# 1x1 convolutions in sixteen 32x32 tiles with turned strips, a 3x3 convolution in sixteen tiles without copies, and smaller changes up to the ending

**Profiler page.** One profiled execution on the slowest core, in us unless ns is written; L12 is line 12 of the kernel. 1 busy time (PEld: TensorE's weight loads), 2 busy tenths in 40 slices (PEclk: granted clock), 3 DMA queues, 4 the chain that ended last, 5 costly groups with the idle time before them and its releaser, 6 DMA issues.

```text
span 303.0 us, 5636 instructions
## 1 busy us (share of the span) xinstructions
PE 265.1 (87%) x2354; PEld 171.2 (56%) x2354; DVE 180.2 (59%) x354; ACT 135.4 (45%) x272; POOL 35.5 (12%) x29
## 2 busy tenths in 40 slices
PE   8899499999999999998969899999998799678960
PEld 7585133497756768887314499423876465332520
DVE  1779638645667665477105533347667767876974
ACT  2750212548572203352101422579557976453343
POOL 9950010000000000300300000000000000002334
PEclk9999989999999999999969995579999999877995
DMA  7349930000000000000890000000000000000003
GB/s 268 144 124 189 247 152 3 0 3 0 0 2 0 0 2 2 2 0 3 200 244 12 2 0 2 0 3 2 0 2 2 0 2 1 2 0 2 0 2 156
DMA packets 3888, 13.48 MB, mean 44 GB/s; under 512 B 956, under 2 KB 1212, under 8 KB 3596
## 3 DMA queue, kind: packets, MB, share of 16 engines
q1 hardware_dynamic: 3480, 12.02, 13.9%
q0 software_dynamic: 384, 1.11, 1.4%
HBM read 5.06 MB, written 1.18 MB: 21 GB/s over the span
## 4 chain that ended last, share of the span: by engine, by line
PE 62%; DVE 13%; ACT 10%; SPq 7%; issue 3%; DMA 3%; POOL 1%; POOLq 0%; DVEq 0%; ACTq 0%
PE ps L491 5%; SPq L327 5%; PE ps L412 5%; PE ps L691 5%; PE ps L675 4%; PE ps L778 3%; PE ps L707 3%; PE ps L735 2%; PE ps L721 2%; ACT row_boxes L1388 2%; PE ps L828 2%; PE ps L866 2%; PE ps L808 2%; PE ps L821 2%; PE ps L612 2%
## 5 line engine op out<-in xcount | busy, mean ns | idle before, releaser
L412 PE MATMUL ps<-pack 128*128 128x128 f32 x264 | 34.0, 280 | 0.6 <-DVE arena L1022 0.6
L412 PEld LDWEIGHTS ps<-pack 128*128 128x128 f32 x264 | 31.2, 192 | 3.4 <-issue 1.9
L491 PE MATMUL ps<-arena,folded 128*32 128x384 f32 x288 | 25.8, 508 | 4.7 <-DMA arena<-arena 4.7
L399 POOL TENSOR_TENSOR arena<-arena,bufs 128x288 f32<-128x288 f32 x8 | 6.4, 794 | 138.9 <-ACT bufs L1403 138.9
L1388 ACT ACTIVATE row_boxes<-ps 128x768 f32<-128x768 f32 (+1 forms) x21 | 18.6, 904 | 2.1 <-PE ps L821 1.0
L491 PEld LDWEIGHTS ps<-arena,folded 128*32 128x32 f32 x288 | 9.4, 113 | 17.6 <-issue 13.1
L1345 ACT ACTIVATE arena<-ps 50x256 f32<-50x256 f32 x16 | 6.0, 376 | 24.8 <-PE ps L658 24.7
L675 PE MATMUL ps<-arena,pack 128*32 128x500 f32 x96 | 13.4, 700 | 3.6 <-DMA arena<-col_boxes 3.6
L1274 ACT ACTIVATE arena<-arena,pack 128x384 f32<-128x384 f32 x6 | 4.2, 708 | 26.1 <-DVE arena L970 26.1
L1115 DVE TENSOR_SCALAR arena<-ps,pack 128x500 f32<-128x500 f32 x5 | 4.0, 798 | 18.5 <-PE ps L675 12.3
L1385 ACT ACTIVATE arena<-ps 128x768 f32<-128x768 f32 (+1 forms) x10 | 9.0, 897 | 12.9 <-PE ps L828 10.2
(11 more groups left out here) (246 smaller groups left out, 555.2 us busy)
## 6 DMA issues: line engine op xcount, KB each, us to landing
arena<-arena SPq DMA_DIRECT2D x12, 200.0 KB, 4.3
arena<-col_boxes SPq DMA_DIRECT2D x18, 130.0 KB, 4.0
pack<-pack_dram SPq DMA_DIRECT2D x1, 1637.0 KB, 7.7
x_in<-x SPq DMA_DIRECT2D x2, 576.0 KB, 4.9
out<-arena SPq DMA_DIRECT2D x3, 384.0 KB, 2.3
pack<-pack_dram SPq DMA_DIRECT2D x1, 1057.0 KB, 8.3
arena<-arena SPq DMA_DIRECT2D x9, 100.0 KB, 2.2
arena<-col_boxes POOLq DMA_DIRECT2D x6, 130.0 KB, 4.6
```

The costliest lines, as they stand in the source:

```text
L412: pe.matmul(ps[:, at, 0:P], operand, operand, start=True, stop=True)
L491: ins = pe.matmul(ps[C * b:C * (b + 1), at, 0:W], CW[:, g, kx, :], src[:, :, kx:kx + HW], start=(kx == 0), stop=(kx == 2), skip_group_chec ...
```

**Timings so far.**

- time, median of 3: 303.95 us (302.71 to 304.85)
- the profiled execution: time, span: 304.91 us, 303.0 us
- TensorE matmul busy: 265.1 us, 87%
- VectorE, ScalarE, GpSimd busy: 180.2, 135.4, 35.5 us
- chain that ended last: PE 62%, DVE 13%, ACT 10%, SP's queue 7%, issue 3%, DMA 3%
- ScalarE from PSUM, 128x288 and 128x768: 500 and 904 ns
- VectorE scalar_tensor_tensor from PSUM, 128x288 and 128x768: 505 and 1073 ns
- VectorE tensor_tensor from PSUM, 128x288: 450 ns
- VectorE reciprocal 128x288, four in layer 0: 1950 ns each
- matmul of a 128x128 weight with 288 columns: two records, about 0.48 us together

**Reference program.**

```
# layer 0
x = gelu(layer_norm_channels(conv1x1(inp)))
cnn, attn_in = split(x)                       # 16 and 16 channels
cnn  = gelu(depthwise3x3(cnn));  attn = channel_attention(attn_in, gate(mean(cnn)))
cnn  = sigmoid(conv1x1(gelu(conv1x1(attn)))) * conv1x1(cnn)
y    = gelu(conv1x1(concat(cnn, attn))) + inp
x1, x2 = split(conv1x1(layer_norm_channels(y)));  x = conv1x1(x1 * x2) + y
# layer 1
x = relu(x + batch_norm(box_filters(relu(batch_norm(conv1x1(x))))))
# layer 2
z = conv3x3(x, padding 2) + biases            # 50x50
x = down2(leaky_relu(up2(z)))                 # separable filters of 12 taps along rows and columns
# layer 3
q, k, v = split(conv1x1(group_norm(x)));  q, k = elu(q) + 1, elu(k) + 1   # 4 heads of 32
o = q (k^T v) / (q . sum(k) + 1e-6)
out = group_norm(conv1x1(o)) + x
```

**Change tried.** Four strips of the four images form a 4x4 square. The input is laid out by the host with the strips on the four partition groups of 32 and the images along the free axis, and each 1x1 convolution is issued as sixteen 32x32 tiles that turn this square (to images on the partition groups and strips along the free axis, and back). Eight strips make two such calls, each of which fills four PSUM banks, and the evictions take two or four strips at once. The variance of all strips goes to one bank, with one square root and one reciprocal for each layer norm; ScalarE squares straight from PSUM. The residual of F2 is added by identity tiles on TensorE, and its eviction is shared by VectorE and ScalarE. The 3x3 convolution reads the padded image in sixteen tiles (4 images by 4 row phases) for each of nine taps, in two parts of 8 and 5 row groups, and the DMAs of copies fall away; transposes and their evictions start after both parts. The interpolation along columns takes both image pairs as one 128-row stationary operand against a weight of twice the width. Keys and queries are issued in tiles of 32 output partitions; transposes of the normalised pixels all come behind the first unit, and the sums start at the fifth unit instead of the seventh. The output projection and its statistics lag by two strips and three instead of one and two; the last scaling and residual are one VectorE instruction a chunk, with the bias added by ScalarE.

```diff
-        def image_pair(half, pair):
-
-            return ZT[64 * half:64 * half + ZS, :].rearrange("p (k m) -> p k m", m=32)[:, :, pair]
+        def image_quad(m):
+
+            return ZT.rearrange("p (k m) -> p k m", m=32)[:, :, m]
...
-            for part, chunks in enumerate((4, CH)):
-                sp.wait_ge(xp_ready, chunks)
-                for b in range(B - 1):
-                    stack2(sp, stack2_in[part], part, b)
-            sp.wait_ge(x3_ready, NS)
+            sp.wait_ge(x3_v, 2)
+            sp.wait_ge(x3_a, 2)
...
-            def variance(group, half, at):
-
-                pe.wait_ge(ln_sq, NS * group + 4 * (half + 1))
+            def variance(group):
+
+                for half in range(2):
+                    pe.wait_ge(ln_sq, 4 * group + 2 * half + 2)
+                    for j in range(4):
+                        ins = pe.matmul(ps[32 * j:32 * j + 32, 0, 0:STRIP], wt["mean_c4"][:, C * half:C * (half + 1)], SQ[:, st(4 * half + j)],
+                                        start=(half == 0), stop=(half == 1), skip_group_check=True)
+                ins.then_inc(ln_var, 1)
+
+            def spread(group, half):
+
+                pe.wait_ge(ln_rstd, group + 1)
                 for j in range(4):
-                    ins = pe.matmul(ps[32 * j:32 * j + 32, at, 0:STRIP], wt["mean_c4"], SQ[:, st(4 * half + j)], start=True, stop=True,
-                                    skip_group_check=True)
-                ins.then_inc(ln_var, 1)
-
-            def spread(group, i, at):
-
-                pe.wait_ge(ln_rstd, 2 * group + i // 4 + 1)
-                pe.matmul(bank(at, STRIP), wt["spread"][:, blk(i % 4)], RS[:, st(i // 4)], start=True, stop=True).then_inc(ln_rep, 1)
+                    q = slice(C * j, C * (j + 1))
+                    ins = pe.matmul(bank(4 * half + j, STRIP), wt["spread"][q, blk(half)], RS[q, :], start=True, stop=True)
+                ins.then_inc(ln_rep, 1)
+
+            def sixteen(f, weights, src, start=True, stop=True):
+
+                for c in range(4):
+                    for r in range(4):
+                        q = slice(C * r, C * (r + 1))
+                        ins = pe.matmul(ps[C * c:C * (c + 1), 4 * f + r, 0:STRIP], weights[q, q], src[q, st(4 * f + c)],
+                                        start=start, stop=stop, skip_group_check=True)
+                return ins
...
+            for f in range(2):
+                pe.wait_ge(x_in[f], 16)
+                sixteen(f, WC, X).then_inc(p1_ps, 1)
+            variance(0)
             pe.wait_ge(pack_in[1], 16)
-            for i in range(NS):
-                if i % 4 == 0:
-                    stay_warm(WARM[2 + i // 4], 7)
-                spread(0, i, i)
+            pe.wait_ge(ln_in, 4)
+            stay_warm(WARM[2], 7)
+            for f in range(2):
+                spread(0, f)
+            pe.wait_ge(ln_mul, 1)
             stay_warm(WARM[4], 0)
...
+            for f in range(2):
+                sixteen(f, MS1, A).then_inc(si1_ps, 1)
+            for f in range(2):
+                pe.wait_ge(si1_sb, f + 1)
+                sixteen(f, wt["si2T"], S1).then_inc(si2_ps, 1)
+            for f in range(2):
+                pe.wait_ge(th_ready, 2 * f + 2)
+                sixteen(f, MA, A, stop=False)
+                pe.wait_ge(gated, 2 * f + 2)
+                sixteen(f, WU0, G, start=False).then_inc(cat_ps, 1)
+            for f in range(2):
+                pe.wait_ge(y_ready, 2 * f + 2)
+                sixteen(f, wt["centre"], Y).then_inc(yc_ps, 1)
+            variance(1)
+            stay_warm(WARM[9], 1)
+
+            def f1(f, s):
+                if s == 0:
+                    pe.wait_ge(ln_mul, 4 + 2 * f + 2)
+                else:
+                    pe.wait_ge(f1a_sb, f1_step(f, 0))
+                    pe.wait_ge(f1_mul, f1_step(f, 0))
+                for weights, which in ((F1A, 0), (F1B, 1)):
+                    for c in range(4):
+                        for i in range(2):
+                            r = 2 * s + i
+                            q = slice(C * r, C * (r + 1))
+                            ins = pe.matmul(ps[C * c:C * (c + 1), 4 * f + 2 * i + which, 0:STRIP], weights[q, q], YC[q, st(4 * f + c)],
+                                            start=True, stop=True, skip_group_check=True)
+                ins.then_inc(f1_ps, 1)
+
+            def f2(f):
+                pe.wait_ge(f1_mul, f1_step(f, 1))
+                sixteen(f, ident, Y, stop=False)
+                sixteen(f, wt["f2T"], XM, start=False).then_inc(f2_ps, 1)
+
+            spread(1, 0)
+            spread(1, 1)
+            for s in range(2):
+                for f in range(2):
+                    f1(f, s)
+            f2(0)
+            f2(1)
 
             pe.wait_ge(pack_in[2], 16)
             for half in range(2):
...
+            for part, chunks in enumerate((4, CH)):
+                pe.wait_ge(xp_ready, chunks)
+                if part == 1:
                     pe.wait_ge(zw_sb, 1)
-                if g >= 3:
-                    copied(pe, zT_v, zT_a, g - 3)
-                for i in range(4 * g, 4 * g + k):
-                    ins = pe.transpose(ps[0:ZS, 5 + g % 3, blk(i % 4)], Z[:, ZS * i:ZS * (i + 1)], ident)
-                ins.then_inc(zT_ps, 1)
-
-
-            stay_warm(WARM[15], 5)
-            pe.wait_ge(xp_ready, 2)
-            for tap in range(9):
-                ky, kx = divmod(tap, 3)
-                ins = pe.matmul(bank(0, ZROWS * ZS), wt["conv_b4"][:, blk(tap)], XP[:, ky:ky + ZROWS, kx:kx + ZS],
-                                start=(tap == 0), stop=(tap == 8))
-            ins.then_inc(conv_ps, 1)
-            for c in range(1, ZC):
-                pe.wait_ge(stack2_in[(c - 1) // 2], 16 * 3 * (B - 1))
-                pe.wait_ge(last2_in[(c - 1) // 2], 16 * 3)
-                for kx in range(3):
-                    for b in range(B):
-                        src = REP[:, b, XS * ZROWS * c:XS * ZROWS * (c + 1)].rearrange("p (r c) -> p r c", c=XS)
-                        ins = pe.matmul(ps[C * b:C * (b + 1), c, 0:ZROWS * ZS], wt["conv_w"][:, C * kx:C * (kx + 1)],
-                                        src[:, :, kx:kx + ZS], start=(kx == 0), stop=(kx == 2), skip_group_check=True)
+                r = z_rows(part)
+                n = r.stop - r.start
+                for tap in range(9):
+                    ky, kx = divmod(tap, 3)
+                    for j in range(4):
+                        top = 4 * r.start + j + ky
+                        for b in range(B):
+                            q = slice(C * b, C * (b + 1))
+                            ins = pe.matmul(ps[C * j:C * (j + 1), B * part + b, 0:n * ZS], wt["conv_b4"][q, P * tap + C * b:P * tap + C * (b + 1)],
+                                            XP[q, top:top + 4 * n - 3:4, kx:kx + ZS], start=(tap == 0), stop=(tap == 8),
+                                            skip_group_check=True)
                 ins.then_inc(conv_ps, 1)
-                for g in from_chunk(c - 1):
-                    columns(g)
-            for g in from_chunk(ZC - 1):
+            for g in range(GZ):
                 columns(g)
-                stay_warm(WARM[17], 4)
 
             all_copied(pe, zT_v, zT_a, GZ)
             for k in range(GU // 2):
-                if 2 * k >= RING:
-                    copied(pe, upW_v, upW_a, 2 * k - RING)
-                    copied(pe, upW_v, upW_a, 2 * k + 1 - RING)
-                for j in range(4):
-                    for half in range(2):
-                        ins = pe.matmul(ps[:, (2 * k + half) % RING, US * j:US * (j + 1)], image_pair(half, 4 * k + j),
-                                        wt["upT"][64 * half:64 * half + ZS, :], start=True, stop=True, skip_group_check=True)
-                        if j == 3:
-                            ins.then_inc(upW_ps, 1)
+                for a in range(2):
+                    if 2 * k + a >= RING:
+                        copied(pe, upW_v, upW_a, 2 * k + a - RING)
+                    for j in range(2):
+                        ins = pe.matmul(ps[:, (2 * k + a) % RING, 2 * US * j:2 * US * (j + 1)], image_quad(4 * k + 2 * a + j),
+                                        wt["upT"], start=True, stop=True)
+                    ins.then_inc(upW_ps, 1)
...
+                        for m in range(0, P, 32):
+                            for e in range(2):
+                                q = slice(64 * e, 64 * e + 64)
+                                ins = pe.matmul(ps[m:m + 32, 2 * (n % 3) + e, 256 * (t % 2):256 * (t % 2 + 1)], XN[q, P * t + m:P * t + m + 32],
+                                                wt["wkT4"][q, 256 * e:256 * (e + 1)], start=True, stop=True, skip_group_check=True)
                 else:
                     c, pair = divmod(n - KU, 2)
-                    for e in range(2):
-                        b = 2 * pair + e
-                        q = slice(C * b, C * (b + 1))
```

(170 more changed lines are left out.)

292 lines of the change are left out of this document (97 added, 195 removed).

**Forecast.** It took TensorE to stand last in most waits of the two most changed stretches, evictions pacing the 1x1 convolutions once tiled. 303.95 - 11 - 1 - 11 - 2.5 - 3 - 2 + 0.5 = about 274 us, 8 in 10 between 266 and 284.

**After the run.** New time over old: 0.9193, so faster.

The changed kernel takes 280.44 us (277.98 to 284.17, 4 runs) against 304.4 us (302.71 to 307.49) of the kernel before in the same comparison: a ratio of 0.9193, 95% interval 0.9149 to 0.9237. Measured again, in one comparison with three variants, it took 279.78 us, ratio 0.9222 (0.915 to 0.9293); the kernel before took 302.49 us there.

The account below looks back on a forecast made before the run.

Parts of the forecast that it names:

- 1x1 convolutions, 11 us forecast: Gate convolutions through F1 and F2, 68.6 to 110.7 us: 31 us for 42, with evictions setting the pace.
- a call of sixteen tiles costs a third of four full matmuls: Layer-0 1x1 convolutions: sixteen tiles run side by side, four strips in about 0.6 us instead of 1.94.
- First norm, 1 us forecast: First layer norm, ahead of the gate convolutions: about 1 us more gained.
- 3x3 convolution, 11 us forecast: Stretch 142 to 176.8 us, with 7 us of column transposes, ends about 11 us earlier.
- the wait for the stacked copies goes: 3x3 convolution: no longer waits for copies, whose last part lands 4.15 us after issue, with 3.6 us of issuing before.
- bounded by streaming: about 6.2 and 4 us: 3x3 convolution: nine taps in sixteen tiles limited by streaming columns, about 6.2 and 4 us.
- Interpolation along columns, 2.5 us forecast: Columns' interpolation, 14.31 us before: about 11.5 us at the upper clock, 2.5 us gained.
- half as many matmuls would be bounded by streaming: Columns' interpolation: half as many matmuls of twice the columns stream about 11.5 us at the upper clock.
- Clock behind the interpolation, 3 us forecast: The 8.9 us after the interpolation, at clock 0.50 before, lose about 3 us if the clock holds.
- Keys and sums, 2 us: Earlier key sums remove the wait ahead of the denominators, about 2 us; key and query tiles stream the same columns.
- Ending, +0.5 us: End of the kernel: six scalings chased by ScalarE cost about 0.5 us.
- The strongest way to a slower end: Tiles sharing rows or columns run serially, 3x3 about 35 us, interpolation 23 us: about 320 us; slower by over 1% 0.02.

Follow-up runs that it names:

- layer-0 part: Kernel before plus only strip input layout, sixteen-tile 1x1 convolutions, one reciprocal a norm, wider evictions, residual on TensorE: 293.85 us, ratio 0.9668.
- layer-2 part: Kernel before plus only the 3x3 convolution in sixteen tiles without copies, its transposes, and 128-row interpolation operands: 292.91 us, ratio 0.9647.

**Why the prediction was right: layers 0 and 2 gave about 10 us each, though most of its terms were mis-sized.**

The forecast was 274 us, 266 to 284, after 303.95; 280.4 us was measured, ratio 0.919. The main cause is that TensorE's work in two of the four layers was rearranged into tiles that run side by side, which in layer 2 also took away DMA copies and a stretch at half clock. With only the layer-0 part put into the kernel before, the ratio was 0.967, and with only the layer-2 part 0.965: 10.0 and 10.7 us of 302.49 us. With the tiles of layer 0 put back to full matmuls in the changed kernel, and all else kept, the ratio was 0.970 (295.38 us) instead of 0.922: without the tiles the wider evictions, the single reciprocal and the residual on TensorE gained nothing.

**1x1 convolutions, 11 us forecast: 8.2 us.** The step that a call of sixteen tiles costs a third of four full matmuls was right in kind: it takes 0.86 to 0.93 us where four matmuls take 1.94; 0.6 was forecast. Of tiles in one array the Trainium skill (TensorE: Matmul & The Clock Gate, section Part 3: Packing small matmuls) says that those at different positions run concurrently, about 4 ns apart. This trace agrees on the first: the 32 records of a call, 0.40 to 0.43 us each, fit into 0.86 us, so about 15 of them overlap (32 x 0.41 / 0.86). It does not on the second: by an estimate from these numbers, (0.86 - 0.41) / 31, the starts are about 15 ns apart. What the forecast left out is the clock. Once tiles shorten TensorE's work it waits for ScalarE and VectorE. In the changed kernel it was busy 8.4 of 12.8 us and then 5.1 of 7.2; the clock was granted at 0.51 in the latter window and at 0.50 behind it, which is the lower of its two levels, 1.2 GHz. The four steps of F1, the first 1x1 convolution behind the second norm, took 8.11 us there. With 15 matmuls that nothing reads put into the waits, the clock held through the first two steps, which took 2.53 us together, while the last two took 4.09. By an estimate from these, four steps at the upper level would be 5.1 us, so the clock costs about 3 us there, about what the stretch's 33.9 us exceed the 31 forecast. The Trainium skill (TensorE: Matmul & The Clock Gate, section HAM oscillation) holds that gaps in TensorE's work bring the clock down. This stretch agrees, as the fall came some 8 us later when waits were filled; the interpolation before the change does not, as the clock fell to 0.50 there while TensorE was busy for 7.2 of 7.2 and 7.1 of 7.1 us. How much filling it takes to hold it through F1 stays open.

**First norm, 1 us forecast: none shown.** The changed kernel starts 1.4 us earlier on the gate convolutions, but both kernels reach the depthwise convolution ahead of them at 37.7 us. Its first 48 records took 4.08 us at a clock of 1.00 instead of 5.42 us at 0.75. No step of the forecast speaks of that and no run isolates it, so this 1.4 us is luck.

**3x3 convolution, 11 us forecast: 8.4 us.** That the wait for the stacked copies goes was right: TensorE waited 3.6 us for them, and then ran its next 24 records in 5.23 us at a clock of 0.50 instead of 2.65. (Ahead of the last copy the forecast puts 3.6 us of issuing; the chain before has 5.6 us of it, 144.7 to 150.3 us.) The step that failed is "bounded by streaming: about 6.2 and 4 us": the convolution took 16.5 us, 6.3 more. It is partly luck that the term missed by 2.6 us only. The forecast's 10.2 us and 7 us of transposes make 17.2 us, while a stretch 11 us shorter than 34.8 leaves 23.8, so it had 6.6 us in it that it gave no reason for; 2.8 us were needed beside the convolution and the 7.15 us from the first transpose to the interpolation. The second part of the convolution issues 144 matmuls of only 250 columns, and TensorE paused for 0.75 to 1.0 us after 128 matmul records with as many weight loads, 256 instructions. With twice the columns in the same matmuls the whole convolution took 17.6 us, 1.1 more, and the pauses were gone, so streaming did not bound it. The first part, with 400 columns, took 8.6 us with no pause at a clock of 1.00; it got its records at the same average rate, one in 28 ns against one in 27 to 29, so the same limit may hold it above 6.2 us, which was not isolated. The Trainium skill (Runtime: NRT & Kernel Launch, section Instruction fetch mechanics) says that instructions come in blocks of 256 and that fetching them is mostly hidden. The spacing of the pauses agrees with the block; pauses of 0.75 to 1.0 us in 3.5 to 3.7 us do not agree with the fetching being hidden, if it is what they are.

**Interpolation along columns, 2.5 us forecast: none.** 14.31 us became 14.48 us. The step that failed is that half as many matmuls would be bounded by streaming. The weight loads stay busy (14.2 of 14.5 us, at a clock of 1.00): 64 loads of 128 rows, each column 32 elements from the next, come every 0.23 us, where 128 loads of 50 rows came every 0.11 us. With neighbouring elements as weights the same matmuls took 11.73 us, the forecast's 11.5, and the record of one load fell from 315 to 190 ns. The forecast had read the kernel before rightly ("its weight loads busy throughout, at equal rate while the clock fell to half") and then dropped it for the new form. The Trainium skill (SBUF — State Buffer, under Door 1: The DMA port swizzle) says that accesses pay a penalty when each one lands in another 16-byte line, four float32 elements; the two runs, 14.48 us at a stride of 32 elements and 11.73 us at 1, agree.

**Clock behind the interpolation, 3 us forecast: 3.4 us.** Right in size and in kind. In the kernel before and with the layer-0 part alone the clock falls to 0.50 in the interpolation and stays there for the filters behind it; in the changed kernel and with the layer-2 part alone it stays at 1.00. Why is open: the forecast only said "if the clock holds", and the 128-row operands were never tried without the new convolution ahead of them.

**Keys and sums, 2 us: 1.1 us. Ending, +0.5 us: -1.2 us.** The step that failed in the first is that earlier sums take away the wait ahead of the denominators: it is still there (2.2 us, 2.15 before), as ScalarE and VectorE pace that point. The last scaling did not get longer: from the norm's statistics to the end 8.7 us became 8.2, and the chain no longer ends in a GpSimd addition (1.8 us each before). Both are read from the traces; neither was changed by itself.

The forecast's 30 us and the trace's 23.4 differ by 2.8 (1x1) + 1.0 (norm) - 1.4 (clock in the depthwise convolution) + 2.6 (3x3) + 2.7 (interpolation) + 0.9 (sums) - 0.4 (clock behind the interpolation) - 1.7 (ending) = 6.5 us, with 0.1 of rounding. The strongest way to a slower end, tiles of one group of rows or columns in series, did not occur: sixteen would have cost 1.94 us a call and cost 0.86.

**What to carry to other kernels.**

Block-diagonal weights of 32 rows are worth tiling into all sixteen positions: a call for four strips took 0.86 us instead of 1.94. The wider evictions that come with it gained nothing without the tiles; tiles with an eviction for each strip were not tried. A saving on TensorE that leaves it waiting can be partly given back by its clock (here, by the estimate above, about 3 us), so price the matmuls behind the waits at the lower level too. Before merging matmuls, look at which of weight load and streaming is busy, and for long runs of 32x32 tiles with as few as 250 columns count instructions and not columns (here one matmul record in 27 to 29 ns).

**What was not expected of the hardware.**

TensorE paused in a long run of short tiles: 2.71 us of 32x32 tiles with 250 columns, then 0.75 to 1.02 us of nothing, once every 128 matmul records; at 400 and 500 columns no pause appeared. A 128x128 float32 weight load out of SBUF costs by its stride: 64 loads and matmuls took 14.48 us with weights 32 elements apart and 11.73 us with neighbouring ones, at the same granted clock of 1.00. And the clock can fall without a gap: in the kernel before it went to 0.50 in the interpolation (128 records of 50 rows and 106 columns) with TensorE busy all the time, while 64 records of 128 rows and 212 columns, as busy, kept 1.00.
